# Late weight casts moved from GpSimd to ScalarE, and the gates' transposes to another bank

### What is the reference?

```python
xn = layernorm(x)                                    # x (8, 4096, 1024) fp32
# recurrent branch (Mamba-like)
xz = xn @ in_proj_w.T; x1, z = split(xz)             # 2048 -> 1024 + 1024 channels
x1 = silu(dwconv4(x1)); z = silu(dwconv4(z))
dtr, Bm, Cm = split(x1 @ x_proj_w.T, [64, 80])       # 16 states
delta = softplus(dtr @ dt_proj_w.T + dt_proj_b)
h = exp(delta * A) * h + delta * x1 * Bm             # a scan over 4096 positions
y = sum_n(h * Cm) + D * x1
s = concat(y, z) @ out_proj_w.T
# expert branch: 8 experts, top 2, and a shared expert
scores = sigmoid(xn @ gate_W) * route_scale
gate = one_hot(top2(scores)) weighted by top2 / their sum
g = silu(sum_e gate_e * (gelu(xn @ W1_e + b1_e) @ W2_e + b2_e)
         + gelu(xn @ Ws1 + bs1) @ Ws2 + bs2)
return x + s * g
```

### Which lines change?

The cast of a LATE piece is made by ScalarE (`act_late`, four places in a step with two pieces each). GpSimd issues the loads and the stores, and waits for ScalarE's cast before each store. Buffers and their number stay: two for the load, two for the cast. The gates' transposes of the finishing work go to bank B3 (before: B1), and ScalarE copies them at the end of its step (before: VectorE, behind its next scan). Two of the layernorm blocks are in other steps: block 3 in step -4 (before -2), block 4 in step -2 (before -1).

```diff
-LN_AT = {-9: 0, -8: 1, -7: 2, -2: 3, -1: 4}
+LN_AT = {-9: 0, -8: 1, -7: 2, -4: 3, -2: 4}
...
         def pe_post(pe, piece):
             p = piece[1]
             if piece[0] == "t":
-                pe.wait_ge(*at(*last["B1"]))
-                last["B1"] = ("gfe", p)
+                pe.wait_ge(*at(*last["B3"]))
+                last["B3"] = ("gfe", p)
                 for tb in range(2):
-                    op = tr(pe, B1T[:, tb * 128:(tb + 1) * 128],
+                    op = tr(pe, B3T[0:8, tb * 128:(tb + 1) * 128],
...
+        def act_late(act, s, n):
+
+            for k in LATE_AT.get(s, ())[2 * n:2 * n + 2]:
+                act.wait_ge(*at("lb%d" % (k % 2), k))
+                if k >= 2:
+                    act.wait_ge(*at("sb%d" % (k % 2), k - 2))
+                act.activation(sb["ys3"][:, (k % 2) * 1024:(k % 2 + 1) * 1024],
+                               sb["wo"][:, (k % 2) * 2048:(k % 2 + 1) * 2048].bitcast(F32), AF.Copy
+                               ).then_inc(*up("cb", k))
+
...
+        def act_gates(act, p):
+            act.wait_ge(*at("gT", p))
+            act.wait_ge(*(at("gm", p - 1, 1) if p else at("ms", 1)))
+            act.activation(gft[0:8, :], B3T[0:8, 0:256], AF.Copy).then_inc(*up("gfe", p))
 
         def act_step(act, s):
...
             if expert:
                 act_xs(act, m, 1)
+            act_late(act, s, 0)
             if s + 1 in LN_AT:
                 act_rstd(act, 2 * LN_AT[s + 1])
...
                 act_ln_transpose(act, 2 * r + 1)
+            act_late(act, s, 1)
             if jobs:
                 act_in_proj(act, jobs[1])
...
                 act_exps(act, 4 * s + 4)
             if m is not None:
                 act_yo(act, m, 0)
+            act_late(act, s, 2)
             if 0 <= s + 1 < NS:
                 act_exps(act, 4 * s + 5)
+            act_late(act, s, 3)
             if m is not None:
                 act_yo(act, m, 1)
+            for piece in POST.get((s, 3), ()):
+                if piece[0] == "t":
+                    act_gates(act, piece[1])
             if r is not None:
                 act_logits(act, r)
             if s - 2 in LN_AT:
...
         def dve_post(dve, piece):
             p = piece[1]
-            if piece[0] == "t":
-                dve.wait_ge(*at("gT", p))
-                if p:
-                    dve.wait_ge(*at("gm", p - 1, 1))
-                dve.tensor_copy(gft[0:8, :], B1T[:, 0:256]).then_inc(*up("gfe", p))
-            elif piece[0] == "s":
+            if piece[0] == "s":
...
         def gp_late(gp, k):
...
-            gp.wait_ge(*at("lb%d" % (k % 2), k))
-            if k >= 2:
-                gp.wait_ge(*at("sb%d" % (k % 2), k - 2))
-            out = sb["ys3"][:, (k % 2) * 1024:(k % 2 + 1) * 1024]
-            gp.tensor_copy(out, sb["wo"][:, (k % 2) * 2048:(k % 2 + 1) * 2048].bitcast(F32)
-                           ).then_inc(*up("cb", k))
             gp.wait_ge(*at("cb", k))
-            gp.dma_start(out=late_piece(dr, k), in_=out).then_inc(*up16("sb%d" % (k % 2), k))
+            gp.dma_start(out=late_piece(dr, k), in_=sb["ys3"][:, (k % 2) * 1024:(k % 2 + 1) * 1024]
+                         ).then_inc(*up16("sb%d" % (k % 2), k))
             if k + 2 < len(LATE):
                 gp_late_load(gp, k + 2)
```

More of the change, by code:

```diff
@@ L256, in build_nc @@
         B3T = ps["B3"][:, :].bitcast(BF16)
-        B1T = ps["B1"][0:8, :].bitcast(BF16)
         def gated(p):
@@ L1629, in gp_late_load @@
         def gp_late_load(gp, k):
+            if k < 2:
+                gp.wait_ge(*at("b1d", 2))
+                gp.wait_ge(*at("ca", len(EARLY) - 1))
             gp.dma_start(out=sb["wo"][:, (k % 2) * 2048:(k % 2 + 1) * 2048].bitcast(F32), in_=late_piece(src, k)
@@ L1635, in gp_late @@
             if k == 0:
-                gp.wait_ge(*at("b1d", 2))
-                gp.wait_ge(*at("ca", len(EARLY) - 1))
                 gp_late_load(gp, 0)
                 gp_late_load(gp, 1)
-            gp.wait_ge(*at("lb%d" % (k % 2), k))
-            if k >= 2:
-                gp.wait_ge(*at("sb%d" % (k % 2), k - 2))
-            out = sb["ys3"][:, (k % 2) * 1024:(k % 2 + 1) * 1024]
-            gp.tensor_copy(out, sb["wo"][:, (k % 2) * 2048:(k % 2 + 1) * 2048].bitcast(F32)
-                           ).then_inc(*up("cb", k))
             gp.wait_ge(*at("cb", k))
-            gp.dma_start(out=late_piece(dr, k), in_=out).then_inc(*up16("sb%d" % (k % 2), k))
+            gp.dma_start(out=late_piece(dr, k), in_=sb["ys3"][:, (k % 2) * 1024:(k % 2 + 1) * 1024]
+                         ).then_inc(*up16("sb%d" % (k % 2), k))
             if k + 2 < len(LATE):
```

### What did one profiled run look like?

The page is one execution under the profiler, slowest core; times in us unless marked ns, Lnnn a source line. Parts: engine busy times, 40 slices in busy tenths (PEclk is TensorE's granted clock), DMA queues, the critical chain, the costliest instruction groups (busy, mean ns, idle before and its releaser), DMA issues.

```text
span 2688.6 us, 35562 instructions; the slowest of 8 cores (2631.0 to 2688.6 us)
## 1 busy us (share of the span) xinstructions
PE 1774.5 (66%) x10204; PEld 927.6 (35%) x10204; DVE 2090.8 (78%) x1738; ACT 1549.1 (58%) x2353; POOL 1223.1 (45%) x899
## 2 busy tenths in 40 slices
PE   2636454555666677767767787678868886647766
PEld 1323222222333333333333444334434443414444
DVE  5518998978998899988998887678868877676741
ACT  2335463553765678767786666566747767444410
POOL 1023553545345466635533455265545645134361
PEclk9877676777888889978898889788988888868888
DMA  9796686787423644564455465866767658453455
GB/s 278 244 257 199 206 242 193 201 256 237 144 106 117 201 142 142 146 189 147 140 177 177 132 215 186 235 194 204 225 206 236 220 191 260 139 166 94 129 161 149
DMA packets 237799, 502.99 MB, mean 187 GB/s; under 512 B 22832, under 2 KB 130395, under 8 KB 220460
## 3 DMA queue, kind: packets, MB, share of 16 engines
q1 hardware_dynamic: 186076, 282.48, 33.5%
q0 software_dynamic: 50528, 217.91, 27.9%
q10 hardware_dynamic: 1008, 0.34, 0.1%
HBM read 388.77 MB, written 112.49 MB: 186 GB/s over the span
## 4 chain that ended last, share of the span: by engine, by line
PE 30%; DVE 21%; ACT 21%; issue 15%; DMA 10%; SPq 1%; POOL 1%; DVEq 1%; ACTq 1%; POOLq 0%
DVE P L1166 11%; PE PA L602 10%; PE B L602 9%; PE PB L602 9%; ACT dA L924 6%; DMA Cb<-d_bc 2%; ACT L978 2%; DMA wo<-d_wout 2%; ACT L1036 2%; DVE P L1174 2%; ACT xst L1027 2%; ACT yo L1065 1%; ACT L924 1%; ACT zt L978 1%; DMA ov_a<-x 1%
## 5 line engine op out<-in xcount | busy, mean ns | idle before, releaser
L1166 DVE TENSOR_TENSOR_SCAN P<-dA,P 128x2057 bf16<-128x2057 f32 x256 | 1146.0, 4477 | 50.7 <-ACT dA L924 50.1
L924 ACT ACTIVATE dA<-delta,A_neg 128x512 f32<-128x512 f32 x1024 | 653.3, 713 | 14.4 <-DVE P L1166 13.6
L602 PE MATMUL B<-P,ident 128*128 128x512 bf16 x1024 | 309.8, 431 | 136.4 <-DVE P L1174 135.3
L1545 POOL COPY cz<-P 128x8 bf16<-128x8 bf16 x112 | 121.4, 1084 | 602.8 <-DVE P L1166 602.7
L1523 POOL DMA_INDIRECT w<-d_w,widx x92 | 322.2, 3502 | 159.0 <-PE PB L602 83.4
L1155 DVE TENSOR_TENSOR P<-u,Bb 128x2048 bf16<-128x2048 bf16 x256 | 318.5, 1244 | 34.1 <-DMA Bb<-d_bc 34.1
L1174 DVE TENSOR_TENSOR P<-P,Cb 128x2048 bf16<-128x2048 bf16 x256 | 314.5, 1228 | 13.1 <-DMA Cb<-d_bc 13.0
L955 ACT ACTIVATE xzh<-B 128x512 bf16<-128x512 f32 x128 | 75.5, 589 | 410.8 <-PE B L602 410.8
L602 PE MATMUL B<-xnt,win 128*128 128x512 bf16 x960 | 273.6, 435 | 16.9 <-ACT xpr L993 12.9
L1182 DVE SCALAR_TENSOR_TENSOR delta<-B,dtb,spl 128x512 f32<-128x512 f32 x64 | 48.0, 750 | 216.2 <-ACT spl L942 214.8
L602 PEld LDWEIGHTS B<-P,ident 128*128 128x128 bf16 x1024 | 101.9, 107 | 281.1 <-issue 213.7
(11 more groups left out here) (222 smaller groups left out, 3121.6 us busy)
## 6 DMA issues: line engine op xcount, KB each, us to landing
wo<-d_wout SPq DMA_DIRECT2D x33, 1024.0 KB, 6.8
wo<-w_w POOLq DMA_DIRECT2D x64, 512.0 KB, 7.6
win<-d_win SPq DMA_DIRECT2D x120, 256.0 KB, 5.3
d_ys<-yo SPq DMA_DIRECT2D x92, 256.0 KB, 6.4
d_w<-ys POOLq DMA_DIRECT2D x64, 256.0 KB, 6.6
Bb<-d_bc SPq DMA_DIRECT2D x32, 512.0 KB, 9.3
Cb<-d_bc SPq DMA_DIRECT2D x32, 512.0 KB, 15.8
ov_c<-d_yz SPq DMA_DIRECT2D x32, 512.0 KB, 5.4
```

The lines of the kernel that those rows point to most:

```text
L602: return pe.matmul(out, lhsT, rhs, start=first, stop=end, skip_group_check=True)
L924: op = act.activation(sb["dA"][:, (Q % 3) * QW + n * SEG + 2:(Q % 3) * QW + (n + 1) * SEG], sb["delta"][:, (s % 2) * T:(s % 2 + 1) * T], A ...
L1166: dve.tensor_tensor_scan(P, sb["dA"][:, (Q % 3) * QW:(Q % 3) * QW + QN], P, 0.0, ALU.mult, ALU.add).then_inc(*up("sc", Q))
L1545: gp.tensor_copy(view(sb["cz"], Q % 32 * 10 + 1, [[10, 2], [2, 4]]), view(sb["P"], (Q % 4) * QW + SEG, [[QW, 2], [SEG, 4]])).then_inc(*up( ...
```

### What were the times without the change?

| | |
|---|---|
| median of 3 runs | 2686.44 us (2683.33 to 2687.99) |
| the profiled execution | 2690.13 us, span of its slowest core 2688.6 us |
| spans of the 8 cores | 2631.0 to 2688.6 us, granted clock 0.838 to 0.849 |
| busy over the span | PE 66%, DVE 78%, ACT 58%, POOL 45% |
| 460 to 520 us of the span, busy | DVE 54.86, ACT 25.82, PE 27.75, POOL 25.81 of 60 |
| 1000 to 1060 us, DVE scans (L1166) | 9 for 35.02 us |
| 460 to 520 us, DVE scans (L1166) | 5 for 23.45 us |
| casts of LATE (L1644) | 80, 115.2 us busy, first at 126.8 us, last at 657.3 us |

### What happened to the run time?

New time over old: 1.0111, so slower.

The changed kernel takes 2718.3 us (median of 4 runs, 2709.86 to 2720.43) against 2687.22 us before: ratio 1.0111, 95% interval 1.0086 to 1.0136, so 31 us slower.

A forecast was written before the change was run, and what follows sets the result against it. VectorE was taken to bound steps 0 to 8, busy 54.86 of 60 us. Late casts +60, layernorm blocks -10, gates -8 and a shorter step -1 at -3 gave +39: 2725 us forecast, range 2668 to 2762.

The forecast's parts named there:

- Delay of ScalarE in each step: Steps with late casts: third pair 2 us, wait for loads 5 to 8, last pair 2; together 9 to 12 us a step.
- The way on which it reaches VectorE: Behind the last pair stand yo, logits and counts, for which TensorE's place sums wait; ScalarE's delay reaches VectorE almost whole.
- Late casts, net: ScalarE's delay less 3 us for quicker VectorE work: 6 to 9 us in each of about eight steps, some 60 us lost.
- Relief of VectorE: Without GpSimd's casts beside them, VectorE's multiplies and scans run quicker: 2 to 4 us a step, taken as 3.
- Layernorm blocks: Layernorm block 3 and its routing, some 10 us of VectorE, leave the scan steps for the start, where VectorE is idle.
- Gates: TensorE waited 44.4 us in nine places for the gates' copy; mostly hidden by other work, so a gain of 8 us.
- -3 for -18: The -3 is the forecast gain of 3 us from a shorter step -1.
- The strongest other way: Last pair's wait under 3 us, or place sums with slack: gains remain, about 2660 us; faster by over 0.2% given 0.25.

### Why was the prediction right: 31 us slower, 38 forecast?

**The main cause of the outcome.** The late casts stand in ScalarE's in-order list with their waits for loads. Behind two of the four pairs stand the second yo copy, the router's logits and the counts, for which TensorE's place sums and VectorE's next routing work wait. The ten steps with late casts take 541.5 us in place of 489.4 (mean of the cores, first scan of step 0 to that of step 10). With the copies kept but the waits taken from ScalarE (a constant tile in place of the piece) they take 488.7 us; with the waits kept and the copies cut to 8 of 1024 columns, 537.2 us. So the waits make the loss; the copies without them leave the ten steps where they were.

**Delay of ScalarE in each step: right in size and in its parts.** The prediction added 2 us for the third pair, 5 to 8 us of waiting before the last pair and 2 us for the last pair, 9 to 12 us. From the first yo copy to the logits ScalarE took 15.2 us (mean of nine steps and eight cores) against 4.3 before, 11 us more: 4.2 us of casts and waits of 1.1 us in the third pair and 5.6 us in the last. But the terms do not stand by themselves. With the copies cut to 8 columns the same way still took 14.9 us, since ScalarE's waits in 220 to 700 us rose from 70.5 to 92.1 us; with the copies whole and no waits it took 8.0 us. A chain of load, cast, issue and next load over two buffers is what ScalarE was tied to.

**The way on which it reaches VectorE: right for most of it, one way left out.** The prediction named the place sums behind the logits. The last pair alone, moved behind the counts, made the ten steps 503.4 us, 38 us of the 52 lost, all of it in steps 3 to 9. VectorE's waits for the place sums fell from 48.8 to 10.1 us and for the counts from 16.6 to 5.1 us (mean of the cores, ten steps). The way left out goes by the softplus, which stands behind the counts in ScalarE's list and for which VectorE's delta waits. Steps 0 to 2 took 148.3 us in the changed kernel, 148.4 with the last pair moved, and 128.2 where ScalarE waited for no load; VectorE waited there 17.4, 22.0 and 3.7 us for the softplus. No run moves the softplus by itself, so this part rests on these waits.

**Late casts, net: +60 forecast, 58 us measured in the ten steps, 40 with the start.** Casts on GpSimd with everything else changed gave 483.9 us for the ten steps, casts on ScalarE 541.5. VectorE's idle time rose by 99 us (56.6 to 155.7) and its busy time fell by 41.5 us (427.3 to 385.8): 9.9 us lost and 4.2 us won a step, where the prediction had 9 to 12 and 3. What it did not see is that the same waiting makes the start shorter: with the casts on GpSimd the first scan comes at 223.7 us, on ScalarE at 206.0 us. It goes with the pace of the loads, not with the engine that casts: where GpSimd waited for the loads and nothing held them back, but ScalarE made the copies, it came at 219.9 us. In 120 to 160 us the DMA engines were busy 0.69, 0.50 and 0.72 of the time in these three kernels (mean of the cores), and VectorE's longest wait for rows of x on the slowest core was 32.5, 21.3 and 38.0 us. That early loads of the weights delay those rows is the likely reading; no run isolates it.

**Relief of VectorE: 3 us a step forecast, 4.2 measured, and used up elsewhere.** Scans of steps 0 to 8 went from 4.67 to 4.44 us on average, and busy time fell as told above. But with ScalarE's copies and no waits the ten steps took 488.7 us against 483.9 with GpSimd's casts: VectorE was busy 385.7 us and idle 103.1. It waited 36.7 us for dA where it had waited 16.5, 14.4 us for place sums where it had waited for none, and 23.8 us for loads of B and C where it had waited 17.0. So once it is quicker, other things end last; how much of that is the copies' own time on ScalarE no run separates. In the kernel before, a cast beside a scan took 4.65 us in place of 1.05, and the multiply that followed the scan 1.99 us in place of 1.20. The Trainium skill ("SBUF — State Buffer", section "SBUF: two separate sides") states that a GpSimd operation that reads SBUF and a VectorE operation with two inputs in SBUF lock one port pair, and that the later of the two blocks until the first has ended. The trace agrees with that rule: the cast started 0.62 us behind the scan and ended 0.84 us after its end.

**Layernorm blocks: -10 forecast, -3 to +7 measured.** The prediction took some 10 us of VectorE's work out of the steps and took their start as free, since VectorE is idle there. The move took 4.6 to 6.6 us of VectorE's busy time out of the ten steps. With the blocks back where they were, the changed kernel took 2713.5 us, the first scan came 13 us earlier and the ten steps 16 us longer. VectorE was idle at the start, but the start still became longer; no run shows by which wait.

**Gates: -8 forecast, -19 measured.** This term was less than half of what it should have been. The prediction took TensorE's 44.4 us of waits for VectorE's copy as mostly hidden. The gates' change alone took the kernel to 2659.6 us (ratio 0.9887, 0.9823 to 0.9951); the stretch from step 59 to the last scan fell from 206.5 to 187.4 us, 19 us by itself. From step 59 on a block is finished in every step, and four of the nine waits, 29 of the 44.4 us, fall there, at the matmul for the next delta.

**The sum.** +58 in the ten steps, -18 at the start, -19 for the gates, and +7 for the layernorm blocks where GpSimd casts (223.7 against 209.2 us at the start, 483.9 against 491.5 in the ten steps) is +28; the mean span of the cores rose by 33.1 us, the kernel's time by 31. The forecast of +39 came by the right cause and with its main term right. That the total came so near is in part luck: three smaller terms were wrong and cancelled in part (-10 for +7, -8 for -19, -3 for -18).

**The strongest other way** (about 2660 us, if the wait for the last pair stayed under 3 us or the place sums had slack) did not come, and by its own conditions: the wait was 5.6 us on average, and VectorE waited 48.8 us for the place sums. Its price was near: with the last pair out of the way of the logits the kernel took 2678.7 us, and with the late casts on GpSimd 2675.2.

### What carries over to other kernels?

Do not put an operation that waits for a transfer into the list of an engine that others wait on, unless the load was issued well before its place; if it must be there, put it behind everything that another engine is waiting for. Here one line moved gave back 38 us of 52. When you price such a move, ask for the whole round of load, cast, issue and next load over the buffers, not for the cast. A busy column that falls is not yet a relief: take busy and idle time over the same steps (here VectorE won 46 us of work in ten steps, 431.5 to 385.8, and idled 98 us more). When a change has several parts, time them apart: the gates' part alone was 1.1% faster, and it was hidden by the 52 us lost in the ten steps.

### What did the runs show of the hardware that was not expected?

- Making ScalarE's copy five times shorter (1053 to 205 ns) did not shorten the steps; waits took its place (70.5 to 92.1 us).
- Holding back the late loads made the first scan earlier: 206.0 us against 223.7 us with the same start otherwise, and 192.8 us against 207.2 us with the blocks of before. Copies on ScalarE with the loads let go gave 219.9 us.
- The median scan was 4.45 us with GpSimd's casts and 4.44 us without; the mean of 4.67 us (steps 0 to 8) came from single scans of up to 5.31 us, while the longest in the changed kernel was 4.45 us.
